# The opening of an attention layer: the order of score maxima, values, second-batch rows and the rotation ahead of it

## The edit

In all three layers the 16 maxima of group 0 come ahead of most of the values' projections (first and third layer: two of the four values' projections stand among the maxima, two behind) or ahead of the second batch's q and k rows (second layer, all four behind). The first group of heads is loaded right after the first two column chunks are stored, not after four. In the rotation batch 0 is rotated ahead of batch 1's subspace product, its norm, transposes and q and k rows are made among the later batches' rotations, and batch 1's norm too; the rotation's products use two banks, not four. Left out below: the list of the jobs' order, which follows the same order, the helpers that name the banks, and the removal of a call that moved.

```diff
@@ -630,8 +636,8 @@
                     sp.dma_start(kT[i][KM:KS, :, :], mT[0]).then_inc(s_ones, 16)
                 scratch_free(n0)
                 store_pair(n0, 0)
+                load_heads(l, 0)
                 store_pair(n0, 2)
-                load_heads(l, 0)
                 for kind in (HIGH, MIDDLE, LOW):
                     store_part(n0, 4, kind)
                 load_heads(l, 1)
...
@@ -874,7 +880,7 @@
 
             def attention(l):
                 if l == 1:
-                    pool.wait_ge(rt_add.sem, rt_add.at(B, 0))
+                    pool.wait_ge(rt_add.sem, rt_add.at(1, 0))
                 nc.gpsimd.memset(mT[0], 1.0).then_inc(ones_set, 1)
                 if l == 2:
                     root(2, "T1", 0)
...
@@ -889,7 +895,8 @@
                 if l == 1:
                     for t in range(TB):
                         square(l, 0, t)
-                    root(l, "T1", 1)
+                        if t == 0:
+                            root(l, "T1", 1)
                     scale_heads(0)
                     for c in range(5):
                         lower_parts(l, 0, c)
...
@@ -1066,9 +1073,11 @@
             for e in range(E):
                 mlp(0, e)
             for b in range(B):
+                if b == 3:
+                    rows_modulated(1, "T1", 0)
                 for c in range(NC3):
                     act.wait_ge(rt_T.sem, rt_T.at(b, c + 1))
-                    nc.scalar.activation(h2T[0:CH, c, b * N:(b + 1) * N], banks3[c][0:CH, :], ACT.Copy).then_inc(rt_h.sem, 1)
+                    nc.scalar.activation(h2T[0:CH, c, b * N:(b + 1) * N], rotation_banks(b)[c][0:CH, :], ACT.Copy).then_inc(rt_h.sem, 1)
             attention(1)
             mlp(1, 0)
             attention(2)
...
@@ -1310,24 +1319,23 @@
                 dve.wait_ge(s_attw[l], 48)
                 if l == 1:
                     for t in range(TB):
-                        keep_qk(l, 0, t)
-                        if t:
-                            sum_squares(0, t - 1)
-                    sum_squares(0, TB - 1)
-                    variance(0)
-                    for t in range(TB):
                         keep_values(l, 0, t)
-                    normed_rows(l, 1)
-                    inverse_deviation(0)
-                    for c in range(5):
+                        if t == 1:
+                            inverse_deviation(0)
+                    for c in range(4):
                         remainder(l, 0, c)
+                    for k in range(16):
+                        maximum(l, k)
+                        if k == 7:
+                            remainder(l, 0, 4)
+                    split_maxima(l, 0)
                     for t in range(TB):
                         keep_qk(l, 1, t)
-                        for k in range(5 * t, 5 * t + 5):
-                            maximum(l, k)
-                            if k == 15:
-                                split_maxima(l, 0)
-                        sum_squares(1, t)
+                        if t:
+                            sum_squares(1, t - 1)
+                    for k in range(16, AHEAD):
+                        maximum(l, k)
+                    sum_squares(1, TB - 1)
                     variance(1)
                     inverse_deviation(1)
                 else:
...
@@ -1338,12 +1346,16 @@
                             remainder(l, 0, c)
                         keep_mod_rows(0, (2, 3), psM[:, 0, :])
                         mods(0, (2, 3), psM[:, 1, :])
-                    for t in range(TB):
+                    for k in range(16):
+                        maximum(l, k)
+                        if k == 11:
+                            for t in range(2):
+                                keep_values(l, 0, t)
+                    split_maxima(l, 0)
+                    for t in range(2, TB):
                         keep_values(l, 0, t)
-                    for k in range(AHEAD):
+                    for k in range(16, AHEAD):
                         maximum(l, k)
-                        if k == 15:
-                            split_maxima(l, 0)
                 for beat in range(16 * NG * B):
                     for k in range(tiles_until(beat - 1), tiles_until(beat)):
                         maximum(l, k)
...
@@ -1639,20 +1651,41 @@
                 assert count[0] == LIN_STEPS, count
                 product(18)
                 step(v.tensor_copy(w_rot, psS[0:D, :, 0:C]))
-                for b in range(B):
+
+                def into_subspace(b):
                     dve.wait_ge(rt_z.sem, rt_z.at(b, 1))
-                    v.tensor_copy(zT[:, b % 2, :], psO[0:D, :]).then_inc(rt_zc.sem, 1)
+                    v.tensor_copy(zT[:, b % 2, :], subspace_bank(b)[0:D, :]).then_inc(rt_zc.sem, 1)
+
+                def rotated(b):
                     for t in range(TB):
                         xt = x[:, b * TB + t, :]
                         dve.wait_ge(rt_mm.sem, rt_mm.at(b, t + 1))
-                        v.tensor_tensor(xt, psS[:, t, 0:C], xt, ALU.add).then_inc(rt_add.sem, 1)
-
-                    if b == 1:
-                        dve.wait_ge(rt_add.sem, rt_add.at(1, 0))
-                        moments(1, "T1", 0)
-                    if b == 2:
-                        for t in range(TB):
-                            normalise(1, "T1", 0, t)
+                        v.tensor_tensor(xt, psS[:, t % 2, 0:C], xt, ALU.add).then_inc(rt_add.sem, 1)
+
+                into_subspace(0)
+                rotated(0)
+                dve.wait_ge(rt_add.sem, rt_add.at(1, 0))
+                moments(1, "T1", 0)
+                into_subspace(1)
+                for t in range(TB):
+                    normalise(1, "T1", 0, t)
+                rotated(1)
+                keep_qk(1, 0, 0)
+                into_subspace(2)
+                keep_qk(1, 0, 1)
+                rotated(2)
+                moments(1, "T1", 1)
+                sum_squares(0, 0)
+                keep_qk(1, 0, 2)
+                into_subspace(3)
+                sum_squares(0, 1)
+                for t in range(TB):
+                    normalise(1, "T1", 1, t)
+                keep_qk(1, 0, 3)
+                rotated(3)
+                sum_squares(0, 2)
+                sum_squares(0, 3)
+                variance(0)
                 dve.wait_ge(rt_add.sem, rt_add.at(B, 0))
 
             def skew_norm(part):
...
@@ -2053,47 +2086,44 @@
 
             def attention(l):
                 pe.wait_ge(s_attw[l], 48)
-                if l == 1:
-                    pe.wait_ge(rt_h.sem, rt_h.at(B, 0))
-                    pe.wait_ge(rt_zc.sem, rt_zc.at(B, 0))
-                    pe.wait_ge(rt_add.sem, rt_add.at(B, 0))
-                elif l == 2:
+                if l == 2:
                     pe.wait_ge(x2_ready.sem, x2_ready.at(ITER0[2], 0))
-                if l == 1:
-                    pe.wait_ge(s_mod, 2 * (l + 1))
-                if l == 1:
-                    pe.wait_ge(s_center, CENTER_STEPS)
-                if l < 2:
+                if l == 0:
                     for c in range(NC3):
                         rows_transposed(l, "T1", 0, c)
                 if l == 1:
-                    for t in range(TB):
-                        project_q(l, 0, t)
-                        project_k(l, 0, t)
                     for t in range(TB):
                         project_values(l, 0, t)
                     for c in range(NC3):
                         rows_transposed(l, "T1", 1, c)
                     for c in range(5):
                         heads_transposed(l, 0, c)
+                    pe.wait_ge(rt_h.sem, rt_h.at(B, 0))
+                    pe.wait_ge(rt_zc.sem, rt_zc.at(B, 0))
+                    pe.wait_ge(rt_add.sem, rt_add.at(B, 0))
+                    for k in range(16):
+                        max_scores(l, k)
+                    max_rows(l, 0)
                     for t in range(TB):
                         project_q(l, 1, t)
                         project_k(l, 1, t)
-                        for k in range(5 * t, 5 * t + 5):
-                            max_scores(l, k)
                 else:
                     if l == 0:
                         mod_products(0, (2, 3), psM[:, 0, :]).then_inc(s_mod_mm, 1)
                         for c in range(5):
                             project_qk(l, 0, c)
                         mod_turned(0, (2, 3), psM[:, 1, :], 2).then_inc(s_mod_mm, 1)
-                    for t in range(TB):
-                        project_values(l, 0, t)
                     if l == 0:
                         pe.wait_ge(s_mod, 2)
-                    for k in range(AHEAD):
+                    for k in range(16):
                         max_scores(l, k)
-                max_rows(l, 0)
+                        if k in (5, 11):
+                            project_values(l, 0, k // 6)
+                    max_rows(l, 0)
+                    for t in range(2, TB):
+                        project_values(l, 0, t)
```

(63 more changed lines are left out.)

## What the kernel has to compute

```python
def _L1_cond_ref(x, cond, P, W, b):            # the rotation
    U, _ = jnp.linalg.qr(P)
    R = _rotation(cond, W, b)                  # expm of a skew matrix per batch
    z = jnp.einsum('btn,nd->btd', x, U)
    z_rot = jnp.einsum('btd,bde->bte', z, R)
    return x + jnp.einsum('btd,nd->btn', z_rot - z, U)
...
def _L2_cond_ref(x, c, w_mod, ..., g_q, g_k, ...):   # the second attention layer
    xn = _ln(x) * (1 + sc_msa[:, None, :]) + sh_msa[:, None, :]
    qkv = (xn @ w_qkv + b_qkv).reshape(B, N, 3, NH, HD).transpose(2, 0, 3, 1, 4)
    q, k, v = (qkv[0], qkv[1], qkv[2])
    q = _ln(q, g_q)                            # only this layer normalises heads
    k = _ln(k, g_k)
    attn = jax.nn.softmax(jnp.einsum('bhqd,bhkd->bhqk', q, k) * HD ** (-0.5), axis=-1)
    o = jnp.einsum('bhqk,bhkd->bhqd', attn, v)
    ...
```

## Baseline

| | before |
|---|---|
| time, median of 3 runs | 2215.23 us (2207.61 to 2218.3) |
| the profiled execution's own time | 2219.53 us |
| its span in the trace | 2217.7 us |
| TensorE matmul busy | 2026.1 us (91%) |
| VectorE busy | 1127.3 us (51%) |
| ScalarE busy | 707.3 us (32%) |
| GpSimd busy | 302.6 us (14%) |
| mean granted TensorE clock | 0.96 |
| waits of L1965 (score maxima) for VectorE's maxima | 38.8 us |
| waits of L1974 (scores) for a DMA into the arena tile | 14.0 us |

### One profiled run, no edit

The page is one execution under the profiler, slowest core; times in us unless marked ns, Lnnn a source line. Parts: engine busy times, 40 slices in busy tenths (PEclk is TensorE's granted clock), DMA queues, the critical chain, the costliest instruction groups (busy, mean ns, idle before and its releaser), DMA issues.

```text
span 2217.7 us, 27232 instructions
## 1 busy us (share of the span) xinstructions
PE 2026.1 (91%) x9818; PEld 988.1 (45%) x9818; DVE 1127.3 (51%) x3339; ACT 707.3 (32%) x1244; POOL 302.6 (14%) x385
## 2 busy tenths in 40 slices
PE   6899999999999999999867878798999899899999
PEld 2233343555555656555533333233556223333555
DVE  2676665226666756532346646573212676675201
ACT  1354556221011011011113544455211355556120
POOL 2012121100000000000032122211110012121100
PEclk8899999999999999999978989899999899999999
DMA  6244331221200100100031241331211044341000
GB/s 201 77 122 133 100 103 49 93 60 33 74 1 3 52 1 1 37 6 1 1 112 62 68 130 58 119 89 35 76 63 49 17 137 133 98 123 44 21 11 22
DMA packets 139204, 144.94 MB, mean 65 GB/s; under 512 B 22927, under 2 KB 125427, under 8 KB 137919
## 3 DMA queue, kind: packets, MB, share of 16 engines
q1 hardware_dynamic: 138351, 142.62, 21.5%
q10 hardware_dynamic: 720, 0.59, 0.1%
HBM read 96.77 MB, written 45.31 MB: 64 GB/s over the span
## 4 chain that ended last, share of the span: by engine, by line
PE 73%; DVE 9%; DMA 6%; issue 6%; ACT 2%; POOL 2%; SPq 1%; ACTq 0%; DVEq 0%; POOLq 0%
PE ps L2216 18%; PE ps L2183 16%; PE ps L1989 6%; PE ps L1965 5%; PE ps L1974 5%; DVE mx L1143 4%; PE ps L1999 4%; PE ps L1907 3%; PE ps L2190 3%; PE ps L1881 2%; DMA q_parts<-arena 2%; DMA arena<-arena 2%; DMA arena<-q_parts 1%; PE ps L1911 1%; PE ps L1859 1%
## 5 line engine op out<-in xcount | busy, mean ns | idle before, releaser
L1143 DVE TENSOR_REDUCE mx<-ps 128x1 f32<-128x512 f32 x768 | 502.9, 684 | 307.2 <-PE ps L1965 304.7
L986 ACT ACTIVATE arena<-ps 128x512 f32<-128x512 f32 x768 | 431.3, 600 | 463.2 <-PE ps L1974 460.7
L1965 PE MATMUL ps<-arena 108*128 108x512 bf16 x768 | 309.4, 406 | 57.3 <-DVE mx L1143 38.8
L1974 PE MATMUL ps<-arena 111*128 111x512 bf16 x768 | 300.3, 397 | 27.8 <-DMA arena<-arena 14.0
L2216 PE MATMUL ps<-w_a,arena 128*128 128x288 f32 x1152 | 288.1, 408 | 0.2 <-PE ps L1859 0.2
L2183 PE MATMUL ps<-h2T,w_a 128*128 128x512 f32 x576 | 265.1, 602 | 2.8 <-issue 2.3
L2216 PEld LDWEIGHTS ps<-w_a,arena 128*128 128x128 f32 x1152 | 215.9, 190 | 66.7 <-issue 9.9
L1989 PE MATMUL ps<-arena 128*32 128x512 f32 x1536 | 213.8, 630 | 2.1 <-ACT arena L986 2.1
L1056 ACT ACTIVATE arena<-ps,w_a 128x512 f32<-128x512 f32 x144 | 88.4, 689 | 355.8 <-PE ps L2190 355.8
L1974 PEld LDWEIGHTS ps<-arena 111*128 111x128 bf16 x768 | 74.8, 99 | 246.0 <-ACT arena L986 117.0
L1965 PEld LDWEIGHTS ps<-arena 108*128 108x128 bf16 x768 | 75.7, 99 | 206.3 <-DVE mx L1143 152.5
(11 more groups left out here) (216 smaller groups left out, 1877.7 us busy)
## 6 DMA issues: line engine op xcount, KB each, us to landing
arena<-k_parts SPq DMA_DIRECT2D x48, 432.0 KB
arena<-q_parts SPq DMA_DIRECT2D x48, 432.0 KB
arena<-inverse_sums SPq DMA_DIRECT2D x48, 256.0 KB
q_parts<-arena SPq DMA_DIRECT2D x24, 384.0 KB, 2.9
k_parts<-arena SPq DMA_DIRECT2D x24, 384.0 KB, 3.5
q_parts<-arena SPq DMA_DIRECT2D x24, 256.0 KB, 3.7
k_parts<-arena SPq DMA_DIRECT2D x24, 256.0 KB, 3.6
arena<-in_w_skew SPq DMA_DIRECT2D x8, 576.0 KB, 4.7
```

Source lines behind the costliest of these rows:

```text
L986: nc.scalar.activation(pT[:, step % 2, j * N:(j + 1) * N], ps[:, k % 3, :], ACT.Exp, scale=SCALE).then_inc(exp_done, 1)
L1143: v.tensor_reduce(m[:, t * G + j:t * G + j + 1], psM[:, k % 2, :], AX_X, ALU.max).then_inc(max_done, 1)
L1965: mmul(psM[:, k % 2, :], qT[n % RING][0:KM, j, t * P:(t + 1) * P], kT[n % RING][0:KM, j, :], start=True, stop=True).then_inc(max_mm, 1)
L1974: mmul(ps[:, k % 3, :], kT[n % RING][0:KS, j, kb * P:(kb + 1) * P], qT[n % RING][0:KS, j, :], start=True, stop=True).then_inc(s_mm, 1)
```

## Timing with the edit

New time over old: 0.9967, so close to no change.

The changed kernel takes 2210.12 us (median of 20 runs, 2202.84 to 2219.38), the kernel before in the same comparison 2217.24 us (20 runs): a ratio of 0.9967, with a 95% interval of 0.9955 to 0.9980. That is 7 us faster, where 17 were forecast. The profiled execution of the changed kernel took 2218.83 us, so its span of 2217.0 us stands almost level with that of before (2217.7 us).

The account below looks back on a forecast made before the run. The prediction took a chain of TensorE waits in each opening, not an engine, as the bound. It summed 12 + 2.5 + 3 = 17 us to 2198 us and predicted 2199 us, 2187 to 2211 eight times in ten.

Parts of the forecast that it names:

- the terms 12, 2.5 and 3: Forecast savings in us: 12 net in the second layer's opening, 2.5 in the first layer's, 3 in the third's.
- the second layer's opening: Second layer up to its first score: heads 14 us earlier, head load 2 to 3 us, less the row block; net 12.
- The premise that what an opening saves moves the end by as much: All three openings lie ahead of the beat lists, so time saved there should move the kernel's end equally.
- The rows 5 us and the heads 14 us earlier: Second layer's rotation: batch 0's q, k rows end some 5 us earlier, heads transposed at about 1122, 14 us earlier.
- The norm's wait and the scaled heads: Second layer: TensorE idles 5.70 us for batch 1's norm, 2.82 us for scaled heads; the norm's wait was to go.
- The earlier head load: 2 to 3 us: Second layer, first heads loaded earlier: claimed to save 2 to 3 us more.
- 33 us instead of 28 from first maximum to first score: Second layer: batch 1's q, k rows in one block of 14 to 16 us behind the maxima lengthen this stretch.
- The outer layers: 2.5 and 3 us: First and third openings: values' projections cover the maxima's DMA wait (3.15 and 3.19 us), saving 2.5 to 3 us each.
- The forecast's way to the other side: Two-bank rotation stalls TensorE and VectorE, batch 1's rows run at lowered clock: 2220 us; slower given 0.06.

## Afterwards

### Why the prediction was wrong in size

The direction was right and the size was not: 17 us were forecast (the terms 12, 2.5 and 3 make 17.5), 7 came (2217.24 to 2210.12 us), and the time lies just inside the upper edge of the range that was given. The main cause of the measured outcome is that the second layer's opening, forecast at 12 us, gives little on balance. Its larger half, the reordered rotation, was to bring the first transposed heads 14 us earlier and brought them 3.3 and 5.8 us earlier in the two traces, because TensorE's granted clock, 1.00 in this stretch before, was 0.85 and 0.91 after. Its other half, the new order of maxima and rows, took that back. With the reordered rotation alone in it, the second layer reaches group 1's maxima 3.6 us sooner (129.88 against 133.45 us from the rotation's first product) and group 3's 3.4 us sooner (179.12 against 182.55); with the new order of maxima and rows alone it reaches them 6.0 us and 3.2 us later (139.41, 185.77). With both, two traces of the changed kernel give 136.83 and 133.22 us, then 185.87 and 182.57.

In time, measured on one chip, the kernel with the first and third layers' openings alone is 2.4 us faster than before, with the rotation added 8.4 us, with the new order added instead it is 0.9 us slower than before, and with everything it is 5.8 us faster, each within 3 to 4 us. So the rotation carries the gain (6.0 and 6.7 us by time, with the old and the new order; 3.4 us at group 3's maxima with the old one), the outer openings add about 2.4 and may add nothing, and the second layer's order of maxima takes about 3 back (3.3 and 2.7 us, not clear of the intervals by time alone). Whether the second layer as a whole gives nothing or loses 3 us, as the landmarks of the two traces say, or gives some 3 us, as the time says, stays open. The premise that what an opening saves moves the end by as much was not borne out either way: of the order's 6.0 us at group 1, 3.2 were left at group 3.

Point by point:

**The rows 5 us and the heads 14 us earlier: the step that failed.** The prediction had batch 0's rows end some 5 us earlier, by filling the rotation's gaps, and the heads transposed 14 us earlier, since the norm's wait behind the rows also goes. From the rotation's first product the last of these rows (a values' product) ends 53.15 us after it in the kernel before, and 58.01 and 55.51 in the two traces of the changed kernel: 4.9 and 2.4 us later. (The q and k rows alone end 0.9 and 1.8 us earlier.) From there to the heads it took 12.41 us before and 4.27 and 4.28 after, so this part gave its 8.1 us, and 3.3 and 5.8 are left of the 14. The rows' ends and the stretches up to them, before, changed and changed again (length, then TensorE's busy time with its instructions, and the granted clock):

```profile
1122.40 0.76 PE L1911 MATMUL ps<-w_qkv,hT 32*128 32x288 f32 x4
...
1123.57 0.75 PE L1944 MATMUL ps<-w_qkv,hT 32*128 32x288 f32 x4
...
core 0: us, PE busy (x), PEclk, DMA share, GB/s
1070.01:1123.16 53.15, 45.98 (x224) 1.00 0.00 1
1066.31:1124.32 58.01, 54.60 (x224) 0.85 0.00 1
1068.66:1124.17 55.51, 51.53 (x224) 0.91 0.00 1
```

The 224 instructions are the same work. Of the 7.2 us that TensorE stood idle before, 3.8 and 3.2 went, against the 5 that the step counted on; but the instructions took 8.6 and 5.6 us longer at the lower clock, for which the step had no term. The sum behind the 5 us is not on record, so no other term of it can be checked. In the changed kernel's timeline batch 1's product into the subspace, and the transposes behind it, run at half speed (granted clock 0.50):

```profile
1074.16 3.07 PE L2354 MATMUL ps<-arena 64*128 64x288 f32 x8 [0.84 <-DVE arena L1657]
...
1077.16 5.38 PE L2347 MATMUL ps<-h2T,arena 96*64 96x512 f32 x6
...
1082.47 2.80 PE L2340 MATMUL ps<-eye,x 128*96 128x128 f32 x12
```

These are 2.6 and 1.3 us more than at the full clock (2.79 and 1.52 us before, when the granted clock was 1.00). A second low stretch came at the rotation's end (0.57, from 1113.4 to 1121.4), where a values' row of eight took 4.21 us instead of 2.21. Ahead of the slow product TensorE waited 0.84 us for VectorE's copy of batch 0, then worked through a chain of product and add on two banks; in the kernel before, the transposes of a later batch stood between the two. The 5.38 us come in all four traces with the reordered rotation and in none of the three with the old one, so the new order brings the fall; what in it does, the chain or something else, no run separates.

**The norm's wait and the scaled heads.** That the norm's wait of 5.70 us goes was right: 0.55 us is left, and the wait for the scaled heads fell from 2.82 to 1.12 us.

**The earlier head load: 2 to 3 us.** Right, and a little small: with the new order alone, transposed heads to first maximum fell from 17.4 to 13.8 us.

**33 us instead of 28 from first maximum to first score.** Right as far as it went: 33.9 in the first trace, 32.1 in the second. But the count stopped at the first score, and the bill goes on. The windows of the changed kernel's trace (us, then busy time by engine, then the granted clock, the DMA share and GB/s) show the sixteen maxima (third line of figures), the block of rows (fourth) and what follows it (fifth).

```profile
core 0: us, PE busy (x) PEld busy (x) DVE busy (x) ACT busy (x) POOL busy (x), PEclk, DMA share, GB/s
1077.10:1090.80 13.70, 13.00 (x67) 7.14 (x66) 5.62 (x17) 4.00 (x6) 3.46 (x7) 0.67 0.01 3
1113.40:1121.40 8.00, 7.32 (x16) 4.03 (x16) 3.33 (x8) 1.59 (x2) 1.15 (x1) 0.57 0.00 0
1142.20:1155.10 12.90, 9.50 (x17) 1.63 (x18) 11.32 (x21) 0.47 (x1) 1.07 (x2) 0.50 0.43 118
1155.10:1172.90 17.80, 16.07 (x53) 9.45 (x54) 3.78 (x8) 0.59 (x1) 3.44 (x3) 0.73 0.28 95
1172.90:1181.60 8.70, 3.90 (x11) 0.80 (x10) 7.96 (x17) 2.68 (x4) 2.12 (x2) 0.62 0.01 2
```

Sixteen maxima run alone at a granted clock of 0.50 (1.2 GHz); the rows behind them start there, 17.3 us for all four (15.5 in the second trace; 14 to 16 were forecast). Before, one of the four row pairs ran inside the wait for the heads' DMA, where it cost nothing, and the other three took 10.7 us of the stretch among the maxima (3.72, 2.72 and 4.23, each with its x4 row):

```profile
1156.31 3.10 PE L1907 MATMUL ps<-w_qkv,hT 128*128 128x288 f32 x8
...
1163.03 2.11 PE L1907 MATMUL ps<-w_qkv,hT 128*128 128x288 f32 x8
...
1168.92 3.62 PE L1907 MATMUL ps<-w_qkv,hT 128*128 128x288 f32 x8
```

The block thus puts 6.6 us (4.8 in the second trace) on the path to buy back the 3.0 us wait. In the fifth line of the windows VectorE is busy 7.96 of 8.70 us and TensorE 3.90. Some 3 us of this are batch 1's last sum of squares, its variance and the inverse deviation (with the square root on ScalarE), which before ran mostly under that wait and now stand between the opening and the beats. They hold the next maximum (3.17 us of idle TensorE) and ScalarE's exponential table (1.28 us, behind the square root). With these steps moved into the beats and nothing else changed, the opening got 3 us shorter (129.98 against 133.22 us to group 1's maxima), though the kernel's time did not show it. A wait that was bought away had been the cover for other work.

**The outer layers: 2.5 and 3 us.** The first was right in the changed kernel's trace (3.0 us at the first score, counted from the span's start); over the other changed traces it lay between 0.4 and 4.3 us, the 0.4 in the second trace of the same kernel. The third was too large: 1.1 us in the first trace, and over the six traces with the new order 2.0 us gained to 0.4 lost (22.0 to 24.4 us from first product to first score, 24.0 before). In the first trace the two values' products behind the maxima ran at the low clock (4.21 us for a row of eight that takes 2.21 at the full one). Together the two openings gave 2.4 us of time, with an interval that still holds nothing.

**The forecast's way to the other side** named a rotation that stalls on two banks and batch 1's rows at a lowered clock, and gave both to the unlikely case. The stall did not come: TensorE's idle time in the rotation fell by 3 to 4 us. The lowered clock did, for the first of batch 1's rows (4.21 us for a row of eight) and also in the rotation itself, where it was not looked for; the rotation gained in spite of it.

The Trainium skill, page "TensorE: Matmul & The Clock Gate", Part 1, says that TensorE's clock is gated by how busy the engine has lately been, with 1.2 and 2.4 GHz as its two levels. The traces agree on the two levels: the same row of eight takes 4.21 us behind the sixteen maxima (granted clock 0.50) and 2.21 us two rows later. What counts as busy they do not show.

### What to carry to other kernels

Before a wait is bought away, list what runs beneath it: here a DMA wait of 3.0 us was covering norm steps and a table load on other engines, and another one a row product, so that removing the first and emptying the second cost about 3 us more than it gave. Work collected into one block behind a stretch that another engine limits started at the low clock here; price such a block by rows that were measured there. And when work is moved into another stretch's gaps, idle time is not the only term: here 3.8 us of it went and the same instructions took 8.6 us longer. A sum of durations taken from the old order held only as long as the clock did.

### What the runs showed that was not expected

The clock fell in the rotation although TensorE had been busy nearly all the time: from 1066.3 to 1077.1 the changed kernel's trace has 9.73 us busy of 10.80 (by modelled ends) and a granted clock of 0.95, and over the next 13.7 us, with 13.00 us busy, 0.67. The low stretch came in both traces of the changed kernel, and in both others with its rotation, at the same product (5.38 us in each). Why is open.

Single executions scatter by more than this change is worth. Over the seven traces, the stretch of the second layer's beats from group 1's to group 15's transposed maxima takes 313.8 to 322.5 us, and the longest and the second shortest value (322.5 and 314.0) belong to the same kernel, the changed one. Landmark stretches of openings repeat far better where the clock was the same (133.45 and 133.45 us in two kernels with the same second layer), so they, not the spans, tell what a change of a few microseconds did; but two traces of the changed kernel differ by 3.6 us there, and a lead at a landmark is not yet a lead at the end.
